# Mamba block with an MoE and a feed-forward branch: paired state outputs, z projected between the pairs, convolution scaled ahead of z, taps alternating with the residual

## The diff under test

TensorE takes the heads two by two: it waits for both masked matrices, issues the long products of both heads, then the short ones, and then the down products of both. The projection of z goes to the banks tA and tB, behind the down products of the pairs 2/3 and 4/5, and no longer to the feed-forward banks behind the heads. The decay rows go to pS, the squares' sum to tA. Behind the heads, TensorE projects four convolution tiles, computes the first feed-forward up product, and projects the fifth tile; before the squares' sum it waits for Silu of z. ScalarE scales four tiles behind the first squaring and one behind the second, and only then computes Silu of z. VectorE runs tap 1, the small ssq operation, tap 2, the residual h1, tap 3 and ffn_norm, where before all three taps stood ahead of ssq, ffn_norm and h1.

```diff
--- before.py
+++ after.py
@@ -246,6 +246,7 @@
         pO_last = [pS[:, 0:D], pG[:, 0:D]]
         ranks_early, ranks_last, totals = pY1[:, 0:NE * EARLY], pY0[:, 0:NE * HALF], pY1[:, 0:NE]
         oslots = tB[:, 0:5 * NOV]
+        pZ = [tA, tB]
         pX, pH, pD, pR = tA, [pG, pY0, pY1], [pS, pW0], [pW1, tB]
         pO_rows = [pW1, tB, pS]
 
@@ -646,7 +647,7 @@
             def decay_row(i, first):
 
                 act.wait_ge(s["dat_ps"], i + 1)
-                act.copy(daT[:], tA[0:HALF * NH, 0:P]).then_inc(s["dat_ready"], 1)
+                act.copy(daT[:], pS[0:HALF * NH, 0:P]).then_inc(s["dat_ready"], 1)
                 act.wait_ge(s["dat_ready"], i + 1)
                 if not first:
                     for n in range(2):
@@ -657,12 +658,14 @@
 
             def silu_z(i, n):
                 act.wait_ge(s["z_ps"], 2 * i + n + 1)
-                act.activation(zs[n].rearrange("p c t -> p (c t)"), pW[n][:, :], ACT.Silu)\
+                act.activation(zs[n].rearrange("p c t -> p (c t)"), pZ[n][:, :], ACT.Silu)\
                     .then_inc(s["zs_ready"], 1)
 
-            def scale_conv(i):
-
-                for c in range(CT):
+            def scale_conv(i, cs, first=False):
+
+                for c in cs:
+                    if not first and c == 2:
+                        act.wait_ge(s["yD_ready"], 2 * i)
                     act.wait_ge(s["xbc_ps"], CT * i + min(c | 1, CT - 1) + 1)
                     act.activation(xch[:, c, :], pC[c // 2][:, (c % 2) * SEQ:(c % 2 + 1) * SEQ], ACT.Identity,
                                    scale=convw[:, c, TAPS - 1:TAPS], bias=convb[:, c:c + 1])\
@@ -705,7 +708,7 @@
             decays(0)
             decays_out(0)
             silu_z(0, 0)
-            scale_conv(0)
+            scale_conv(0, range(CT), True)
             silu_z(0, 1)
             decay_row(0, True)
             relu(0, 0)
@@ -734,9 +737,10 @@
                     act.wait_ge(s["g_ready"], 2 * b + n + 1)
                     at = slice(2 * n, 2 * n + 2)
                     act.activation(gsq[:, at, :], g[:, at, :], ACT.Square).then_inc(s["gsq_ready"], 1)
+                    if not last:
+                        scale_conv(i, range(CT - 1) if n == 0 else [CT - 1])
                 if not last:
                     silu_z(i, 0)
-                    scale_conv(i)
                     silu_z(i, 1)
                     relu(i, 0)
                     relu(i, 1)
@@ -856,27 +860,30 @@
                 return product(bank_[:, (c % 2) * SEQ:(c % 2 + 1) * SEQ],
                                [(winT[:, k, at:at + P], hT[:, k, :]) for k in range(KD)])
 
-            def project_z(i, n, first):
-                if not first:
-                    pe.wait_ge(s["yf_ready"], HALF * (i - 1) + n + 1)
+            def project_z(i, n):
+                if n:
+                    pe.wait_ge(s["xnT_ready"], i + 1)
+                pe.wait_ge(s["hT_ready"], KD * (i + 1))
                 for c in (2 * n, 2 * n + 1):
-                    ins = by_channel(pW[n], c, c * P)
+                    ins = by_channel(pZ[n], c, c * P)
                 ins.then_inc(s["z_ps"], 1)
 
             def decay_rows(i):
                 pe.wait_ge(s["dA_ready"], i + 1)
-                pe.transpose(tA[0:HALF * NH, 0:P], dA[:], ident).then_inc(s["dat_ps"], 1)
-
-            def project_conv(i, first):
-                for c in range(CT):
+                pe.wait_ge(s["gate_used"], i + 1)
+                pe.transpose(pS[0:HALF * NH, 0:P], dA[:], ident).then_inc(s["dat_ps"], 1)
+
+            def project_conv(i, first, cs):
+                for c in cs:
                     if not first and c in (2, 4):
                         pe.wait_ge(s["yD_ready"], 2 * (i - 1) + c // 2)
                     by_channel(pC[c // 2], c, DI + c * P).then_inc(s["xbc_ps"], 1)
 
-            def ffn_up(i, q):
+            def ffn_up(i, q, first=False):
 
                 if q < 2:
-                    pe.wait_ge(s["zs_ready"], 2 * i + q + 1)
+                    if not first:
+                        pe.wait_ge(s["yf_ready"], HALF * (i - 1) + q + 1)
                 else:
                     pe.wait_ge(s["relu_ready"], PAIRS * i + q - 1)
                 for f in (2 * q, 2 * q + 1):
@@ -905,16 +912,15 @@
             pe.wait_ge(s["dtgate_ready"], 2)
             project_dt(0)
             pe.wait_ge(s["ld_win"], 16)
-            pe.wait_ge(s["hT_ready"], KD)
-            project_z(0, 0, True)
-            project_conv(0, True)
-            project_z(0, 1, True)
+            project_z(0, 0)
+            project_conv(0, True, range(CT))
+            project_z(0, 1)
             decay_rows(0)
             pe.wait_ge(s["ld_up"], 16)
             for q in range(PAIRS):
-                ffn_up(0, q)
+                ffn_up(0, q, True)
             state_gram(0)
-            pe.wait_ge(s["dat_ready"], 1)
+            pe.wait_ge(s["zs_ready"], 2)
             x_by_token(0, None)
             pe.wait_ge(s["ld_down"], 32)
             pe.wait_ge(s["wo_ready"], 1)
@@ -948,7 +954,7 @@
 
                 pe.wait_ge(s["gsum_ready"], b + 1)
                 for half in range(HALF):
-                    ins = pe.matmul(tB[:, half:half + 1], gsum[:, half * P:(half + 1) * P], ones[:, 0:1],
+                    ins = pe.matmul(tA[:, half:half + 1], gsum[:, half * P:(half + 1) * P], ones[:, 0:1],
                                     start=True, stop=True)
                 ins.then_inc(s["ssq_ps"], 1)
 
@@ -979,21 +985,26 @@
                         ffn_down(half, f)
                     enter(i)
 
-                for hd in range(NH):
-                    pe.wait_ge(s["M_ready"], NH * b + hd + 1)
-                    m = L[:, hd % RING, :]
-                    cols = slice(hd * HD, (hd + 1) * HD)
-                    lo, at = (hd % 2) * HD, (hd // 2 % 2) * SEQ
-                    yb = pY[hd // 4]
-                    pe.matmul(yb[lo:lo + HD, at:at + SEQ], xdt[:, 0, cols], m[:, 0:SEQ], start=True, stop=False)
-                    pe.matmul(yb[lo:lo + HD, at + P:at + SEQ], xdt[:, 1, cols], m[:, SEQ:SB], start=False, stop=True)\
-                        .then_inc(s["y_ps"], 1)
-                    more = 1 if last else BETWEEN[hd]
+                for hd in range(0, NH, 2):
+                    pe.wait_ge(s["M_ready"], NH * b + hd + 2)
+                    heads = []
+                    for e in (hd, hd + 1):
+                        lo, at = (e % 2) * HD, (e // 2 % 2) * SEQ
+                        heads.append((pY[e // 4][lo:lo + HD, at:at + SEQ], L[:, e % RING, :],
+                                      slice(e * HD, (e + 1) * HD)))
+                    for yb, m, cols in heads:
+                        pe.matmul(yb, xdt[:, 0, cols], m[:, 0:SEQ], start=True, stop=False)
+                    for yb, m, cols in heads:
+                        pe.matmul(yb[:, P:], xdt[:, 1, cols], m[:, SEQ:SB], start=False, stop=True)\
+                            .then_inc(s["y_ps"], 1)
+                    more = 2 if last else BETWEEN[hd] + BETWEEN[hd + 1]
                     for half, f in downs[n:n + more]:
                         ffn_down(half, f)
                     n += more
-                    if hd == 1 and not last:
+                    if hd == 0 and not last:
                         project_dt(i)
+                    if hd in (2, 4) and not last:
+                        project_z(i, hd // 2 - 1)
 
                 if last:
                     pe.wait_ge(s["g_ready"], 2 * b + 1)
@@ -1004,26 +1015,24 @@
                     gated_squares(b)
                     meanwhile(0)
                 else:
-                    pe.wait_ge(s["hT_ready"], KD * (i + 1))
-                    project_z(i, 0, False)
                     decay_rows(i)
-                    project_conv(i, False)
-                    project_z(i, 1, False)
+                    project_conv(i, False, range(CT - 1))
+                    ffn_up(i, 0)
+                    project_conv(i, False, [CT - 1])
+                    pe.wait_ge(s["zs_ready"], 2 * i + 1)
                     gated_squares(b)
                     pe.wait_ge(s["g_ready"], 2 * (b + 1))
-                    pe.wait_ge(s["gate_used"], i + 1)
+                    pe.wait_ge(s["dat_ready"], i + 1)
                     out_product(pO, range(KI)).then_inc(s["o_ps"], 1)
-                if not last:
-                    ffn_up(i, 0)
                     ffn_up(i, 1)
                     ffn_up(i, 2)
+                    pe.wait_ge(s["zs_ready"], 2 * (i + 1))
 
                 pe.wait_ge(s["h1_ready"], HALF * (b + 1))
                 to_channels(tB, h1).then_inc(s["h1T_ps"], 1)
                 if not last:
                     ffn_up(i, 3)
                     state_gram(i)
-                    pe.wait_ge(s["dat_ready"], i + 1)
                 if last:
                     meanwhile(1)
                 pe.wait_ge(s["h1T_ready"], b + 1)
@@ -1443,15 +1452,15 @@
                     ffn_sum(b, 0)
                 if not last:
```

(13 more changed lines are left out.)

## What the kernel has to compute

```python
xn = layernorm(x)
x = x + mamba_moe(xn) + layernorm(square(relu(xn @ up_w)) @ down_w + (xn @ expert_weight) * sum_of_2_largest(xn @ gate_w))

# inside mamba_moe(x), batch by batch:
z, xBC, dt = split(rmsnorm(x) @ in_proj_w.T)          # 512, 640, 8 channels
xBC = silu(causal_conv(xBC, 4 taps) + conv_b)         # -> xs (512), B (64), C (64)
dt = softplus(dt + dt_bias);  dA = exp(-exp(A_log) * dt)
h_t = dA_t * h_{t-1} + dt_t * x_t B_t;  y_t = h_t C_t + D * x_t    # 8 heads of 64 channels
y = rmsnorm(y * silu(z)) @ out_proj_w.T + x           # called h1 in the kernel
y = y + moe(rmsnorm(y))                               # top 2 of 8 experts, 1024 hidden
```

## Baseline

| | |
|---|---|
| median of 3 runs | 335.97 us (335.48 to 337.0) |
| the profiled execution: its own time, span | 338.09 us, 336.3 us |
| TensorE matmul busy | 297.8 us, 89% of the span |
| VectorE busy | 247.1 us, 73% |
| ScalarE busy | 150.4 us, 45% |
| GpSimd busy | 152.7 us, 45% |
| mean granted clock of TensorE, of full speed | 0.948 |

### Its profile

The page is one execution under the profiler, slowest core; times in us unless marked ns, Lnnn a source line. Parts: engine busy times, 40 slices in busy tenths (PEclk is TensorE's granted clock), DMA queues, the critical chain, the costliest instruction groups (busy, mean ns, idle before and its releaser), DMA issues.

```text
span 336.3 us, 5055 instructions
## 1 busy us (share of the span) xinstructions
PE 297.8 (89%) x1758; PEld 253.5 (75%) x1758; DVE 247.1 (73%) x603; ACT 150.4 (45%) x283; POOL 152.7 (45%) x181
## 2 busy tenths in 40 slices
PE   1999999999999999994985639699999999999990
PEld 1887668876788767882554429599999999999990
DVE  3278964878567884769688939959897887979730
ACT  1763527346165443473015513345564665556400
POOL 5435240331464216467003482417883846645252
PEclk9999999999999999998699567879999999999997
DMA  7949503000050000401000020536564767653032
GB/s 254 363 164 392 210 1 129 0 0 0 0 189 0 0 0 25 163 25 38 2 0 13 22 68 1 172 104 174 185 181 146 185 179 227 193 182 37 1 40 34
DMA packets 14039, 34.45 MB, mean 102 GB/s; under 512 B 1665, under 2 KB 9665, under 8 KB 11969
## 3 DMA queue, kind: packets, MB, share of 16 engines
q1 hardware_dynamic: 10176, 29.41, 24.5%
q0 software_dynamic: 3712, 4.72, 8.6%
q10 hardware_dynamic: 128, 0.03, 0.1%
HBM read 28.89 MB, written 5.28 MB: 102 GB/s over the span
## 4 chain that ended last, share of the span: by engine, by line
PE 61%; DVE 17%; ACT 5%; POOL 4%; issue 4%; DMA 4%; SPq 2%; ACTq 1%; POOLq 0%; DVEq 0%
PE bank L825 22%; PE bank L1105 14%; PE bank L927 9%; PE bank L988 6%; DVE dense L1249 5%; DMA x<-in_x 3%; PE bank L1082 2%; PE bank L989 2%; PE bank L1125 2%; ACT dense L667 1%; PE bank L1135 1%; DVE hs_lo_all L1533 1%; SPq L324 1%; POOL out L554 1%; POOL keep L418 1%
## 5 line engine op out<-in xcount | busy, mean ns | idle before, releaser
L554 POOL DMA_INDIRECT out<-eo,slot x24 | 36.7, 1528 | 44.2 <-DVE eo L1537 36.4
L779 ACT ACTIVATE hs_all<-bank 128x288 f32<-128x288 f32 x64 | 26.4, 413 | 32.9 <-PE bank L825 32.9
L825 PE MATMUL bank<-xT_hi,w_hi 128*128 128x288 f32 x128 | 39.7, 310 | 1.0 <-DVE xT_lo L1525 1.0
L927 PE MATMUL bank<-keep 128*128 128x256 f32 x128 | 39.8, 428 | 0.0
L825 PE MATMUL bank<-xT_hi,w_lo 128*128 128x288 f32 x128 | 39.0, 304 | 0.0
L825 PE MATMUL bank<-xT_lo,w_hi 128*128 128x288 f32 x128 | 38.6, 302 | 0.0
L544 POOL DMA_INDIRECT xg<-xf_s,slot x24 | 29.0, 1208 | 15.4 <-issue 6.6
L1105 PE MATMUL bank<-hs_hi_all,w_hi 128*128 128x288 f32 x112 | 35.7, 319 | 0.0
L1105 PE MATMUL bank<-hs_lo_all,w_hi 128*128 128x288 f32 x112 | 33.9, 303 | 0.0
L1105 PE MATMUL bank<-hs_hi_all,w_lo 128*128 128x288 f32 x112 | 33.9, 303 | 0.0
L825 PE MATMUL bank<-xhT,dense 128*128 128x256 f32 x144 | 33.9, 395 | 0.0
(11 more groups left out here) (224 smaller groups left out, 664.3 us busy)
## 6 DMA issues: line engine op xcount, KB each, us to landing
wraw<-in_w SPq DMA_DIRECT2D x16, 1024.0 KB, 5.6
dense<-da_s SPq DMA_DIRECT2D x8, 512.0 KB, 4.5
dense<-in_in_projT SPq DMA_DIRECT2D x1, 1160.0 KB, 6.5
keep<-in_up SPq DMA_DIRECT2D x1, 1024.0 KB, 8.6
keep<-in_down SPq DMA_DIRECT2D x1, 1024.0 KB, 11.5
xf_s<-xf SPq DMA_DIRECT2D x4, 256.0 KB, 2.1
out<-shn SPq DMA_DIRECT2D x4, 256.0 KB, 2.2
x<-in_x SPq DMA_DIRECT2D x2, 256.0 KB, 5.8
```

Of the source, the lines that this page charges most:

```text
L554: gp.indirect_dma_start(out, bass.IndirectOffsetOnAxis(ap=rows_of(t, c), axis=0), eo[0:SUBS[c], t % 2, c, :], None, compute_op=ALU.add)\
L779: act.activation(hs[:, f, 0:n], pH[f % 3][:, 0:n], ACT.Silu).then_inc(s["hs_ready"], 1)
L825: ins = pe.matmul(out_, l, r, start=(n == 0), stop=(n == len(pairs) - 1))
L927: ins = pe.matmul(pW[half][:, 0:D], tok(u, f, half), wdn[:, f, :], start=(f == 0), stop=(f == KU - 1))
```

## Timing with the edit

Run time went up by 1.6%.

The changed kernel takes 341.95 us (median of 4 runs, 341.43 to 343.12), and the kernel before took 336.49 us beside it (median of 4 runs, three of them from 335.48 to 337.0 us). The fourth took 989.17 us and is no part of the ratio, which compares fast runs. The ratio is 1.0165, with a 95% interval of 1.0138 to 1.0192: slower by 1.65%, where 332 us was forecast. The profiled execution took 343.12 us, with a span of 341.3 us (before 336.3 us). The mean granted clock of TensorE over the span fell from 0.948 to 0.92, and in the four executions it lay between 0.92 and 0.927.

What follows compares the result with a forecast made beforehand. TensorE was taken to set the loop's time, 40.3 us a batch; 336.0 us less 0.6 in the loop, 2 from earlier squares and 1.5 from pairs in the last batch gave about 332 us, range 327 to 337 us.

Steps and rivals of the forecast that it cites:

- the net in the loop: Loop batches on TensorE: time gained by paired heads less the added waits, some 0.3 us gained a batch.
- 3.5 us from the pairs: TensorE's eight heads in a loop batch: about 7.9 us falls to 4.4 us with partial overlap.
- the wait on the second head: Start of a batch's heads on TensorE: the first pair waits 0.7 us for its second head.
- the wait on Silu of z: TensorE in the loop: waits for Silu of z behind the last scaling, about 2.4 us a batch.
- the forecast's sum: Whole kernel: 336.0 - 0.6 - 2 - 1.5 = about 332 us, from the loop and the last batch.
- Eight heads without overlap: TensorE's heads in a loop batch, taken in pairs whose streams do not overlap: estimated at 6.0 us.
- The strongest way to a slower kernel: Loop: pairs do not overlap, waits outweigh fewer shape changes by some 1.3 us a batch, 337.5 us; slower by over 0.5%: 0.16.
- The last batch: After the loop: h1 some 2.4 us earlier, so GpSimd's squares end about 2 us earlier; pairs save about 1.5 us more.
- pairs would save 1.5 us in it: Last batch's heads on TensorE: taking them in pairs at the lower clock there saves about 1.5 us more.

## Afterwards

### Why the prediction was wrong

**The main cause.** The new order on ScalarE made TensorE stand idle for 2.56 us in each of the three loop batches, until Silu of z had freed its bank, and behind each of these gaps the granted clock was 0.55, 0.70 and 0.54 over the squares' sum and the out projection, which took 7.13, 5.69 and 7.36 us in place of 3.90 us. The wait cost 7.7 us and the lower clock 8.5 us in the profiled execution, together more than the 11.6 us that the heads gave, taken in pairs with z projected between them. With Silu of z put ahead of the convolution's scalings, and all else of the change kept, the kernel took 329.63 us, 2.2% less than before, and its loop ended 16.0 us sooner than the changed kernel's. With the wait kept and the idle stretch filled with products that serve nothing, it took 336.76 us, as before the change (ratio 1.0004). In ratios to the kernel before, 1.0165, 1.0004 and 0.9778, the clock makes 1.6 points of the 3.9 between the changed kernel and the one with Silu of z first, and the wait, with what hung on it, the other 2.3; both are net of what the last batch gave back.

**The step that failed: the net in the loop.** It was put at a gain of 0.3 us a batch: 3.5 us from the pairs, 0.7 us for the wait on the second head, 2.4 us for the wait on Silu of z. (These make 0.4 us, and the forecast's sum has 0.6 us for three batches, where 0.3 us a batch make 0.9 us.) Each of these terms was near: the traces show 3.87, 0.69 to 0.95 and 2.56 us. What was missing is a term behind the wait, the price of the clock, 1.8 to 3.5 us a batch, which turns the gain into a loss. The wait was counted as idle time alone, though the lower clock was reckoned with in the last batch. The profile before had the hint: there, behind a gap of 4.74 us, the granted clock was 0.66 from 158 to 168 us, and one head's long product took 1.09 us in place of 0.65 us. The Trainium skill, "TensorE: Matmul & The Clock Gate", section "Part 1: The HAM clock gate (the "warmup" mystery)", says that the gate has two rates and that the array falls back to the half rate when it has been idle; the granted clock of 0.54 behind an idle 2.57 us agrees.

**The pairs.** They were taken to overlap in part, since no row showed it. They overlap in full: two heads take 0.80 us, where one took 0.79 us. Eight heads without overlap were put at 6.0 us, but that does not follow from the forecast's own terms: eight times 0.79 us and four changes of shape at 0.2 us make 7.1 us. The Trainium skill, "TensorEngine Tiling (Array Packing)", section "Key Properties", says that different tiles of the array work in parallel; the trace agrees, with float32 products of 64 columns that go to the two halves of a bank's partitions, one behind the other in the queue. The strongest way to a slower kernel was named as pairs that do not overlap, with 337.5 us; by its own terms it costs 2.3 us a batch and not 1.3 us. The kernel was slower, by another road.

**The last batch.** It was forecast to give 2 us because the residual h1 would be earlier, GpSimd's three squares would follow sooner, and the last batch's heads behind them. That failed twice over. In the changed kernel h1 was not earlier: it starts 30.5 us behind its batch's first pair (151.13 - 120.66) where it started 29.9 us behind its first head (145.27 - 115.36), since it waits for the slow out projection. And with Silu of z ahead of the scalings, where h1 does come sooner (25.4 us, 136.33 - 110.89), the heads of the last batch still wait, but for VectorE: its second masked matrix ends at 151.69 us, and GpSimd's squares ended at 149.61 us. The kernel before shows how little stood behind the squares: its first masked matrix (VectorE, L1389) ended at 157.71 us, 0.4 us ahead of the squares, so with VectorE as it was, earlier squares could give no more than that.

```profile
154.45 3.65 POOL L418 TENSOR_TENSOR keep<-keep 128x512 f32<-128x512 f32 x3
...
157.19 0.52 DVE L1389 TENSOR_TENSOR dense<-dense,bank 128x384 f32<-128x384 f32 x1
...
158.20 1.09 PE L988 MATMUL bank<-dense 128*64 128x256 f32 x2 [4.74 <-POOL keep L418]
```

A pair needs two masked matrices, and VectorE makes them slowly there. The timeline of VectorE in the changed kernel:

```profile
160.30 0.69 DVE L1391 TENSOR_TENSOR_SCAN dense<-dense,eye 128x256 f32<-128x256 f32 x1
160.91 1.42 DVE L1392 TENSOR_TENSOR_SCAN dense<-dense,eye 128x128 f32<-128x128 f32 x1
162.25 1.46 DVE L1391 TENSOR_TENSOR_SCAN dense<-dense,eye 128x256 f32<-128x256 f32 x1
163.63 1.19 DVE L1392 TENSOR_TENSOR_SCAN dense<-dense,eye 128x128 f32<-128x128 f32 x1
164.75 0.52 DVE L1398 TENSOR_TENSOR dense<-dense,bank 128x384 f32<-128x384 f32 x1
```

and that of GpSimd at the same time:

```profile
160.40 1.65 POOL L498 TENSOR_TENSOR shn<-shn,h 128x512 f32<-128x512 f32 x1
162.01 3.65 POOL L419 TENSOR_TENSOR keep<-keep 128x512 f32<-128x512 f32 x3
```

Three scans take 1.42, 1.46 and 1.19 us here and 0.40, 0.69 and 0.40 us in the loop, where GpSimd is idle. The kernel before had this as well (a 128-column scan of 1.43 us), but hid it behind the 4.74 us in which its heads waited for GpSimd. So the time from the product of B and C at the end of the loop to the first head grew from 9.37 us (158.20 - 148.83) to 10.66 us (167.11 - 156.45). With nothing but the pairs put into the kernel before it is 10.73 us, so it is the second matrix that costs this and not the rest of the change. The other part of the forecast for the last batch, that pairs would save 1.5 us in it, was too small: from the first head to the out projection it takes 11.42 us in place of 15.68 us, 4.3 us less. Both together give 3.0 us in the last batch, where 3.5 us were forecast. That is luck: one part was 3.3 us too high, the other 2.8 us too low. They turn the 7.6 us lost in the loop into 4.7 us at the out projection of the last batch (178.53 - 173.88); the spans differ by 5.0 us.

**What the runs leave open.** They do not tell why the second of the three gaps cost 1.79 us and the others 3.23 and 3.46 us. With an up product moved into the wait (334.74 us), several short gaps stood in each loop batch, and the clock fell behind them in one batch of three: at which gap, and why only there, was not taken apart. How much of the 4.3 us in the last batch's heads is the pairs and how much the clock is not separated either: with the pairs alone in the kernel before, the same stretch took 14.70 us at a granted clock of 0.62, and in the changed kernel 11.42 us at 0.84.

### What to carry to other kernels

When a change puts an idle stretch on TensorE, price what runs behind it too: here 2.56 us of waiting made the products behind it up to 3.5 us longer. When moving an operation down an engine's list, ask which bank it holds and who comes next for it; here the table load and Silu of z stood behind a scaling that itself waited for TensorE, and putting them first turned a loss of 1.65% into a gain of 2.2%. Two products that fill half the array each are worth issuing back to back: that alone took the kernel to 332.33 us. Work that does not need their producer fits between such pairs while it catches up: z projected there took away a wait of 1.34 us a batch.

### What was not expected of the hardware

Two heads with 64 output channels each, issued one after the other, took as long as one (0.48 us to the next product for both long products, and for one head's alone). Behind idle stretches of 2.56 us the granted clock was 0.54 to 0.70 over the next 5.7 to 7.4 us.

VectorE's scans over two operands in SBUF take about 3.5 times as long at the worst (1.42 us against 0.40 us) while GpSimd runs elementwise products and sums on SBUF. The Trainium skill, "SBUF — State Buffer", section "SBUF: two separate sides", says that GpSimd and VectorE share one pair of ports as an exclusive lock, held for a whole instruction, and that a VectorE operation with two SBUF inputs meets it where the GpSimd operation reads SBUF; the rows of VectorE and GpSimd above agree, as scans slow down in just the stretch in which GpSimd has instructions of 1.2 to 1.65 us one behind the other. That the lock is the cause was not tested apart.
